# Transformer block with experts: transposes of the normed rows by DMA, and the steps around them rescheduled

## The chip, the cores and the metric

One core of a Trainium2 chip runs the whole program. The metric is the device time of one execution in microseconds; for a version it is the median of several executions.

## The reference

The input is x of shape (16, 512, 512) in float32: 16 sequences of 512 tokens of width 512. One pre-norm block is computed:

```
x = x + attention(layernorm(x))      # 16 heads of 32, causal, with projections Wqkv and Wo
x = x + ffn(layernorm(x))            # per token: a shared MLP of width 512, and 4 of 32 experts
```

The ffn has a router (sigmoid scores, groups, the four best experts), experts of width 256 that take at most 320 tokens each in the order of the tokens, and a shared silu-gated MLP of width 512 that every token passes.

## The kernel before

Every matrix product is made of float16 pieces: an operand is split into a high half and a low half (what the high half leaves over), and a product is three matmuls, high x high, low x high, high x low (`product`, lines 220 to 222).

The program has two parts. The first goes through the 16 sequences; the second through the 32 experts and is not touched. The first part is a software pipeline of **turns** 0 to 17. Turn i makes q, k and v of sequence i, the attention of sequence i-1, and the output projection, second norm, router and shared MLP of sequence i-2, and it prepares the first norm of sequence i+1. Turns 2 to 14 hold all of that; turn 15 has no next sequence, turn 16 no projections and turn 17 no attention.

A turn is a list of 126 **slots**. Each engine walks through the slots in order and issues what its own part of the plan has for that slot: PE (matmuls), ACT (exponentials, copies, norms), DVE (maxima, low halves, statistics, routing) and POOL (triangular masks, low halves of q and k, the scales of the norms, scatter DMAs). The engines are tied by semaphores alone, so a slot is a place in an order and not a length of time; a slot in which an engine has nothing takes none of its time. What stands where is written by hand: `GROUPS` (line 60) gives the order of the dense products, mostly four pieces (slots) to a group, and `Plan` (line 90) derives other slots from the ends of the groups.

In each quarter of 30 slots one of the four head groups of the attention is done: ten fills of transposed scores (`scores_T`, line 605) followed by exponentials on ACT (`exp`, line 739), triangular masks on POOL (`triangles`, line 1243, at slots 11 and 20 of the quarter), the denominators turned by PE (`denominators`, line 630, at slot 21), their copy on ACT (slot 22), and the product of probabilities and values (`values`, line 647, at slot 24), which VectorE multiplies by the inverses (slot 27). The fills of plain scores for the maxima and sums (`scores`, `maxima`, `sums`) lie at the slots of `S_AT`.

Both layer norms work on four tiles of 128 tokens. DVE makes mean and variance; POOL turns them into a scale and a shift (`scales`, lines 1222 to 1227); ACT applies them (`norm`, line 723). For a product the features must lie on the partitions, so each normed tile is **transposed on PE** by four float32 transposes into a PSUM bank (kind `xT`, line 557, for the first norm, kind `x2T`, line 568, for the second). From there ACT copies the high half (line 690) and DVE the low half (line 1043) into `xT`, which serves both norms in turn. In `GROUPS` the x2T groups stand between the v groups and the xT groups between the down products.

```
          + [("v", 0, 4)] + [g for t in range(1, TT) for g in (("v", t, 4), ("x2T", t - 1, 1))]
          + [("x2T", TT - 1, 1), ("router", 0, 4)]
          + [(w, j, 4) for j in range(IB) for w in ("gate", "up")]
          + [("down", 0, 4), ("xT", 0, 1), ("xT", 1, 1), ("down", 1, 4), ("xT", 2, 1), ("xT", 3, 1)]
```

In slots: x2T at 57, 62, 67 and 68, the router at 69 to 72, the gates and ups at 73 to 104, the down products from 105, xT at 109, 110, 115 and 116. The second norm is applied at slots 15, 19, 23 and 27, the statistics of the first norm at 90, 93, 96 and 99, its scale two slots later, and it is applied at 100, 102, 104 and 106.

SP issues the DMAs in program order (`turn`, line 457): the maxima of a head group into the stacked q (`place_maxima`, line 426), the normed rows to DRAM for the experts (line 467), the stacks of q and k (`stack`, line 405), the load of the next x (`load_next`, line 446, into the buffer that also holds the second norm), residuals and stores. A wait in that list holds up all that stands behind it. POOL issues the scatter DMAs of the routing records (`scatter`, line 1252), every third slot from 61.

Of the kernel before, what the change touches and what calls it, by code (L numbers as in the profile page):

```python
# [61 lines left out]
          + [("v", 0, 4)] + [g for t in range(1, TT) for g in (("v", t, 4), ("x2T", t - 1, 1))]  # L62
          + [("x2T", TT - 1, 1), ("router", 0, 4)]
          + [(w, j, 4) for j in range(IB) for w in ("gate", "up")]
          + [("down", 0, 4), ("xT", 0, 1), ("xT", 1, 1), ("down", 1, 4), ("xT", 2, 1), ("xT", 3, 1)]
# [3 lines left out]
            + [g for t in range(TT) for g in (("xT", t, 1), ("none", 0, 2))])  # L69

GROUPS_1 = ([g for m in range(HG) for w in ("q", "k") for g in ((w, m, 4), ("none", 0, 4))]
            + [g for t in range(TT) for g in (("v", t, 4), ("none", 0, 5))] + [("none", 0, 9)] + [("xT", t, 1) for t in range(TT)])

GROUPS_16 = ([("none", 0, 4)] + [g for t in range(TT) for g in (("out", t, 4), ("none", 0, 1))] + [("pos", 0, 1), ("none", 0, 2)]
             + [g for t in range(TT) for g in (("x2T", t, 1), ("none", 0, 1))] + [("router", 0, 4)]
# [4 lines left out]
GROUPS_17 = ([("out", t, 4) for t in range(TT)] + [("none", 0, 4)] + [("x2T", t, 1) for t in range(TT)] + [("router", 0, 4)]  # L80
# [4 lines left out]
COUNT = {"xT": TT, "q": 2 * HG, "k": 2 * HG, "v": TT, "out": TT, "x2T": TT, "router": 1, "gate": 2 * IB, "up": 2 * IB,  # L85
# [6 lines left out]
class Plan:  # L92

    def __init__(self, groups, slots, route_pace, route_now, route_late, scatters, scores=None, stats=(90, 93, 96, 99)):
# [6 lines left out]
        self.scale2 = {ends["out", t] + 2: t for t in range(TT) if ("out", t) in ends}  # L101
        self.qlo = {ends[w, g] + 2: (w, g) for g in range(HG) for w in PROJ[0:2] if (w, g) in ends}
# [16 lines left out]
        self.ln1 = {slot + 10 - t: t for t, slot in enumerate(stats)}  # L119

# [52 lines left out]
def schedule(i):  # L173
# [3 lines left out]
    for kind, n, pieces in plan_of(i).groups:  # L177
        if kind in PROJ:
            here, s = whole or i < BATCH, i
        elif kind == "xT":  # L180
            here, s = whole or i + 1 < BATCH, i + 1
# [134 lines left out]
def sequences(nc, a, c, ps, begin, ahead):  # L316
    with ExitStack() as ctx:
# [10 lines left out]
        for n in ("xT", "v", "out", "x2T", "router", "pos", "down"):  # L328
# [3 lines left out]
        xT_ready, v_ready, x2T_ready = sem("xT_ready"), sem("v_ready"), sem("x2T_ready")  # L332
# [3 lines left out]
        xT_hi, x2T_hi, hT_hi, h_ready = sem("xT_hi"), sem("x2T_hi"), sem("hT_hi"), sem("h_ready")  # L336
# [37 lines left out]
        def bank_wait(eng, kind, m, s):  # L374
# [9 lines left out]
            elif kind == "x2T":  # L384
                eng.wait_ge(x2T_ready, s * TT + m + 1)
# [14 lines left out]
        def score_group(i, back, hg, proj, attn):  # L400
            if back:
                return (i - 1, hg) if attn else None
            return (i, hg) if proj else None

# [8 lines left out]
        def _(sp):  # L413
# [32 lines left out]
            def load_next(i, fin):  # L446
                b = i - 2
                sp.wait_ge(done["xT"], (i + 1) * TT)
                if fin:
                    sp.wait_ge(x2n_stored, (b + 1) * 16)  # L450
                for t in range(TT):
                    if fin:
                        sp.wait_ge(done["x2T"], b * TT + t + 1)
                    sp.dma_start(c["xin"][:, t, :], x_v[i + 1][:, t, :]).then_inc(xin_loaded[t], 16)

            def turn(i, par, proj, attn, fin, nxt):
# [15 lines left out]
                if nxt:  # L472
                    load_next(i, fin)
                if in_first(i):
# [7 lines left out]
                if fin:  # L482
                    store(b, 0)
                if proj:
# [38 lines left out]
        def _(pe):  # L523
# [10 lines left out]
            def dense(i, slot, groups, before):  # L534
# [23 lines left out]
                elif kind in ("q", "k"):  # L558
                    if k == 0 and kind == "q" and m == 0:
                        pe.wait_ge(xT_ready, (s + 1) * TT)  # L560
# [4 lines left out]
                elif kind == "x2T":  # L565
# [3 lines left out]
                elif kind == "router":  # L569
                    pe.wait_ge(x2T_ready, s * TT + k + 1)  # L570
                    for j in range(DK):
                        last = product(pe, bank[:, k * E:(k + 1) * E], both(c["xT"], ALL, j, slice(k * P, (k + 1) * P)),
                                       both(c["rwT"], ALL, j, ALL), j == 0, j == DK - 1)
                elif kind in ("gate", "up"):
                    w = c["sgT"] if kind == "gate" else c["suT"]
                    last = product(pe, bank[:, :], both(w, ALL, k, blk), both(c["xT"], ALL, k, ALL), k == 0, k == DK - 1)
# [104 lines left out]
        def _(act):  # L681
            def copies(par, slot, groups):
# [5 lines left out]
                if kind in ("xT", "x2T"):  # L688
                    done_wait(act, kind, m, s)
                    act.activation(c["xT"][0][:, :, m * P:(m + 1) * P], bank[:, :].rearrange("p (k t) -> p k t", k=DK),  # L690
                                   ACT.Copy, scale=XS).then_inc(xT_hi if kind == "xT" else x2T_hi, 1)
# [89 lines left out]
            def turn(i, par, proj, attn, fin, nxt):  # L781
                plan, groups = plan_of(i), schedule(i)
                for slot in range(plan.slots):
# [11 lines left out]
                    if fin and slot in plan.ln2:  # L795
                        norm2(i - 2, plan.ln2[slot])
# [41 lines left out]
        def _(dve):  # L838
# [188 lines left out]
            def copies(slot, groups):  # L1027
# [12 lines left out]
                elif kind in ("xT", "x2T"):  # L1040
                    dve.wait_ge(xT_hi if kind == "xT" else x2T_hi, s * TT + m + 1)
                    cols = slice(m * P, (m + 1) * P)
                    dve.scalar_tensor_tensor(c["xT"][1][:, :, cols], bank[:, :].rearrange("p (k t) -> p k t", k=DK), XS,  # L1043
                                             c["xT"][0][:, :, cols], ALU.mult, ALU.subtract
# [663 lines left out]
```

## Time and profile before

| | us |
|---|---|
| median of 3 runs | 2326.51 (2326.07 to 2328.6) |
| the profiled execution | 2326.34 |
| its span, first to last instruction | 2324.6 |
| a full turn (there are 13, turns 2 to 14), as from 1007.80 to 1121.95 | 114.15 |
| turns 15, 16, 17 | 110.5, 90.8, 52.1 |
| the experts, from 1910 on | 414 |
| busy in the span: PE, ACT, DVE, POOL | 2163.0, 1599.2, 1515.0, 1036.2 |

Durations in the text are of the profiled execution. The span leaves out what lies ahead of the first instruction and behind the last, 1.7 us. Engines in the rows: PE is TensorE, PEld its weight loads, DVE is VectorE, ACT is ScalarE, POOL is GpSimd, SPq the queue of SyncE. A row names the line of the code, the operation, and the tiles as output<-input; the tile `xT` stands for the transposed rows of both norms, `x2n` for the normed rows and the loaded x.

### The profile page before, as it was taken

How to read it: one execution, taken by the hardware profiler on the slowest of the kernel's cores; microseconds unless marked ns; L12 is line 12 of the kernel's file. 1: busy time of each engine (PE TensorE's matmuls, PEld its weight loads, DVE VectorE, ACT ScalarE, POOL GpSimd, SP SyncE). 2: the span in 40 equal slices, each digit the busy share in tenths (PEclk: the TensorE clock that was granted, in tenths of full speed). 3: DMA queues.
4: the chain of work that ended last, by engine and by line, in shares of the span. 5: the costliest groups of instructions: out<-in, count | busy, mean ns of one | idle time of the engine just before them, and what ended most of it. 6: DMA issues, size and time to landing. Idle time of an engine off the chain costs nothing. (4 is left out here: it accounts for less than half of the span.)

```text
span 2324.6 us, 42103 instructions
## 1 busy us (share of the span) xinstructions
PE 2163.0 (93%) x13964; PEld 1125.3 (48%) x13964; DVE 1515.0 (65%) x5010; ACT 1599.2 (69%) x3889; POOL 1036.2 (45%) x1496
## 2 busy tenths in 40 slices
PE   7779999999999999999999999999998877999997
PEld 3334444444444444444444444444444435666664
DVE  5654767676666666666676767676667665767664
ACT  5457787868686868686777777777777524666664
POOL 4223144343434344444444343434343635777785
PEclk9889999999999999999999999999999998999998
DMA  7022222222222222222222222222212026999996
GB/s 238 15 70 62 59 68 66 69 68 66 74 62 69 69 62 68 64 65 64 65 65 65 65 65 64 65 65 65 65 47 83 29 100 182 248 247 249 243 249 126
DMA packets 158361, 222.39 MB, mean 96 GB/s; under 512 B 37824, under 2 KB 91168, under 8 KB 158144
## 3 DMA queue, kind: packets, MB, share of 16 engines
q1 hardware_dynamic: 128512, 176.79, 25.4%
q0 software_dynamic: 28672, 42.12, 8.9%
q8 instruction: 111, 1.82, 0.3%
q10 hardware_dynamic: 960, 0.79, 0.1%
q14 instruction: 106, 0.87, 0.1%
HBM read 112.65 MB, written 56.46 MB: 73 GB/s over the span
## 5 line engine op out<-in xcount | busy, mean ns | idle before, releaser
L764 ACT ACTIVATE junk<-junk,nmax 128x512 f32<-128x512 f32 x960 | 541.1, 576 | 144.1 <-DVE nmax L1072 142.4
L1072 DVE CUSTOM_DVE_ANT_0 junk<-scores,maskrow 128x512 f32<-128x512 f32 (+3 forms) x1024 | 464.4, 486 | 208.2 <-PE scores L600 188.0
L754 ACT ACTIVATE probs<-scores_T 128x512 f32<-128x512 f32 x640 | 376.9, 606 | 55.0 <-PE scores_T L617 54.7
L1248 POOL TENSOR_SCALAR_AFFINE_SELECT probs<-probs 128x256 f32<-128x256 f32 x512 | 195.1, 417 | 329.3 <-ACT probs L754 328.9
L1256 POOL DMA_INDIRECT slots_dram<-rec,idx x256 | 263.9, 1031 | 112.7 <-issue 80.3
L600 PE MATMUL scores<-stack_k,stack_q 96*128 96x512 f16 (+3 forms) x1024 | 248.9, 304 | 36.9 <-DVE nmax L1072 34.8
L617 PE MATMUL scores_T<-stack_q,stack_k 97*128 97x512 f16 (+3 forms) x1024 | 246.7, 303 | 30.7 <-ACT probs L754 29.5
L1241 POOL TENSOR_TENSOR split_q<-glu,split_q 128x512 f16<-128x512 f32 x64 | 76.3, 1192 | 384.9 <-ACT split_q L701 384.9
L764 ACT ACTIVATION_READ_ACCUMULATOR junk<-junk,nmax 128x1 f32 x960 | 204.9, 213 | 0.0
L220 PE MATMUL dense<-xT_hi,wqkv_hi 128*128 128x512 f16 x512 | 196.5, 384 | 1.5 <-DVE xT_lo L1043 1.5
L221 PE MATMUL dense<-xT_lo,wqkv_hi 128*128 128x512 f16 x512 | 195.6, 382 | 0.0
L222 PE MATMUL dense<-xT_hi,wqkv_lo 128*128 128x512 f16 x512 | 195.4, 382 | 0.0
L617 PEld LDWEIGHTS scores_T<-stack_q,stack_k 97*128 97x128 f16 x1024 | 93.0, 98 | 173.1 <-ACT probs L754 87.0
L1351 POOL DMA_INDIRECT out<-ex_y,ex_sidx x96 | 153.2, 1596 | 43.6 <-issue 25.6
L600 PEld LDWEIGHTS scores<-stack_k,stack_q 96*128 96x128 f16 x1024 | 96.2, 98 | 147.4 <-DVE nmax L1072 55.0
L1043 DVE SCALAR_TENSOR_TENSOR xT_lo<-dense,xT_hi 128x512 f16<-128x512 f32 x128 | 87.9, 690 | 114.6 <-ACT xT_hi L690 114.6
L1331 POOL DMA_INDIRECT ex_xg<-x2n_dram,ex_gidx x96 | 129.0, 1344 | 72.6 <-PE scores L1376 35.8
L626 PE MATMUL o_ps<-probs,v 128*32 128x512 f32 (+3 forms) x2048 | 151.1, 435 | 3.0 <-POOL probs L1248 2.7
L701 ACT ACTIVATE glu<-dense,bqk 128x512 f32<-128x512 f32 x128 | 90.5, 707 | 68.4 <-PE dense L222 67.8
L1223 POOL TENSOR_SCALAR mv<-mv 128x1 f32<-128x1 f32 x128 | 29.9, 234 | 230.7 <-DVE mv L856 229.1
L220 PE MATMUL dense<-sdT_hi,hT_hi 128*128 128x512 f16 x256 | 97.5, 381 | 17.8 <-DVE hT_lo L1064 17.6
L719 ACT ACTIVATE glu<-dense 128x512 f32<-128x512 f32 x64 | 38.7, 605 | 107.9 <-PE dense L222 107.8
(292 smaller groups left out, 5433.5 us busy)
## 6 DMA issues: line engine op xcount, KB each, us to landing
stack_q<-split_q SPq DMA_DIRECT2D x384, 64.0 KB, 2.0
stack_k<-split_k SPq DMA_DIRECT2D x372, 64.0 KB, 2.2
out<-xres SPq DMA_DIRECT2D x67, 256.0 KB, 3.1
x2n<-in_x SPq DMA_DIRECT2D x64, 256.0 KB, 3.7
xres<-in_x SPq DMA_DIRECT2D x64, 256.0 KB, 3.0
x2n_dram<-x2n SPq DMA_DIRECT2D x16, 1024.0 KB, 4.3
stack_q<-in_W_gate SPq DMA_DIRECT2D x16, 512.0 KB, 3.6
stack_q<-in_W_up SPq DMA_DIRECT2D x16, 512.0 KB, 5.4
```

The source lines that it names most:

```text
L220: pe.matmul(out, w[0], x[0], start=start, stop=False)
L221: pe.matmul(out, w[0], x[1], start=False, stop=False)
L222: return pe.matmul(out, w[1], x[0], start=False, stop=stop)
L600: last = pe.matmul(bank[:, at:at + cols], c["stack_q"][0:SROWS, hg, h, qt * P:(qt + 1) * P], c["stack_k"][0:SROWS, hg, h, 0:cols], start=T ...
L617: last = pe.matmul(bank[:, at:at + cols], c["stack_k"][0:SROWS + 1, hg, h, kt * P:(kt + 1) * P], c["stack_q"][0:SROWS + 1, hg, h, kt * P:k ...
L626: last = pe.matmul(bank[h * HD:(h + 1) * HD, kt * P:SEQ], loaded(kt, h), c["probs"][:, h, PCOL[kt]:PCOL[kt] + n], start=kt == 0, stop=kt = ...
L754: act.activation(to, at, ACT.Exp, scale=SCALE / (QS * QS)).then_inc(exp_done, 1)
L764: last = act.activation(x, x, ACT.Exp, scale=-1.0, bias=c["nmax"][:, hg % 2, m:m + 1], accum_out=c["sums"][:, hg % 2, m:m + 1])
L1072: last = dve.tensor_tensor_reduce(out=c["junk"][:, JUNK_AT[f], at:at + cols], in0=ps["scores"][f % 2][:, at:at + cols], in1=c["maskrow"][: ...
L1248: last = pool.affine_select(out=blk, in_=blk, compare_op=ALU.is_ge, fill=0.0, base=0, pattern=[[0, 2], [1, P]], channel_multiplier=-1)
L1256: pool.indirect_dma_start(out=a["slots"], out_offset=bass.IndirectOffsetOnAxis(ap=c["idx"][:, t, k:k + 1], axis=0), in_=c["rec"][:, t, k, ...
L1351: pool.indirect_dma_start(out=to, out_offset=bass.IndirectOffsetOnAxis(ap=e_["sidx"][q][:, ch:ch + 1], axis=0), in_=of, in_offset=None, co ...
```

## The change

Both norms' rows are split into halves before they are transposed, and DMAs on SP's queue transpose them; PE no longer does, but for the first sequence. ACT copies the high half of a normed tile from SBUF into a staging row, DVE makes the low half beside it (`row_hi`, `row_lo` for the first norm, `row2_hi`, `row2_lo` for the second), and four DMAs of 128 x 1024 float16 values each write the halves transposed. The staging rows lie in the buffers of the split q and k (first norm) and of the hidden layer (second norm), whose layouts change for that. The second norm gets a transposed buffer of its own, `x2T`. POOL applies the second norm in place of ACT. The statistics of the first norm move from slots 90 to 99 to slots 69 to 78, its application with them to 79, 81, 83 and 85. The denominators and their copy move from slots 21 and 22 of a quarter to 23 and 24. The slots of the transposes stay empty, two of the four of the xT ahead of the first down product. SP loads the next x ahead of the third quarter's maxima, where it stood behind the stacks. The ring for POOL's DMA descriptors takes 4096 bytes of a partition.

```diff
@@ GROUPS (the other lists likewise)
-          + [("v", 0, 4)] + [g for t in range(1, TT) for g in (("v", t, 4), ("x2T", t - 1, 1))]
-          + [("x2T", TT - 1, 1), ("router", 0, 4)]
+          + [("v", 0, 4)] + [g for t in range(1, TT) for g in (("v", t, 4), ("none", 0, 1))]
+          + [("none", 0, 1), ("router", 0, 4)]
           + [(w, j, 4) for j in range(IB) for w in ("gate", "up")]
-          + [("down", 0, 4), ("xT", 0, 1), ("xT", 1, 1), ("down", 1, 4), ("xT", 2, 1), ("xT", 3, 1)]
+          + [("none", 0, 2), ("down", 0, 4), ("down", 1, 4), ("none", 0, 2)]
@@ Plan
-    def __init__(self, groups, slots, route_pace, route_now, route_late, scatters, scores=None, stats=(90, 93, 96, 99)):
+    def __init__(self, groups, slots, route_pace, route_now, route_late, scatters, scores=None, stats=(69, 72, 75, 78)):
...
+        self.hi2 = {slot + 1: t for slot, t in self.ln2.items()}
+        self.lo2 = {slot + 2: t for slot, t in self.ln2.items()}
...
+        self.hi1 = {slot + 1: t for slot, t in self.ln1.items()}
+        self.lo1 = {slot + 2: t for slot, t in self.ln1.items()}
...
-DEN_SLOT = {base + 21: q for q, base in enumerate(QUARTER)}
+DEN_SLOT = {base + 23: q for q, base in enumerate(QUARTER)}
...
-READ_SLOT = {base + 22: q for q, base in enumerate(QUARTER)}
+READ_SLOT = {base + 24: q for q, base in enumerate(QUARTER)}
@@ SP
             def load_next(i, fin):
                 b = i - 2
-                sp.wait_ge(done["xT"], (i + 1) * TT)
+                if in_first(i):
+                    sp.wait_ge(done["xT"], TT)
+                else:
+                    sp.wait_ge(x_rows, i * TT)
...
+            def turn_x(s):
+
+                sp.wait_ge(done["v"], s * TT)
+                for t in range(TT):
+                    sp.wait_ge(x_rows, (s - 1) * TT + t + 1)
+                    sp.dma_start(turned("xT", t), x_row(t), transpose=True).then_inc(x_turned, 16)
+
+            def turn_x2(b):
+
+                need(sp, gu_done, b * 2 * IB)
+                for t in range(TT):
+                    sp.wait_ge(x2_rows, b * TT + t + 1)
+                    sp.dma_start(turned("x2T", t), x2_row(t), transpose=True).then_inc(x2_turned, 16)
...
                     sp.dma_start(x2n_v[b], c["x2n"][:, :, :]).then_inc(x2n_stored, 16)
+                    turn_x2(b)
+                if nxt and not in_first(i):
+                    load_next(i, fin)
                 if attn:
                     place_maxima(i - 1, 2)
                 if proj and not in_first(i):
                     stacks(i)
...
                 if attn:
                     place_maxima(i - 1, 3)
+                if nxt and not in_first(i):
+                    turn_x(i + 1)
@@ PE
                     if k == 0 and kind == "q" and m == 0:
-                        pe.wait_ge(xT_ready, (s + 1) * TT)
+                        if in_first(s):
+                            pe.wait_ge(xT_ready, TT)
+                        else:
+                            pe.wait_ge(x_turned, s * TT * 16)
...
-                elif kind == "x2T":
-                    pe.wait_ge(ln2_normed, s * TT + m + 1)
+                elif kind == "router":
+                    if k == 0:
+                        pe.wait_ge(x2_turned, (s + 1) * TT * 16)
                     for j in range(DK):
-                        last = pe.transpose(bank[:, j * P:(j + 1) * P], c["x2n"][:, m, j * P:(j + 1) * P], ident)
@@ ACT
+            def row_hi(s, t):
+                if t == 0:
+                    act.wait_ge(stacked[0], s * STACK_DMAS * 16)
+                act.wait_ge(ln1_normed, s * TT + t + 1)
+                act.activation(x_row(t)[:, 0:D], c["xin"][:, t, :], ACT.Copy, scale=XS).then_inc(x_rows_hi, 1)
+
+            def row2_hi(s, t):
+                if t == 0:
+                    need(act, done["down"], s * TT)
+                act.wait_ge(ln2_normed, s * TT + t + 1)
+                act.activation(x2_row(t)[:, 0:D], c["x2n"][:, t, :], ACT.Copy, scale=XS).then_inc(x2_rows_hi, 1)
...
-                    if fin and slot in plan.ln2:
-                        norm2(i - 2, plan.ln2[slot])
+                    if nxt and slot in plan.hi1:
+                        row_hi(i + 1, plan.hi1[slot])
+                    if fin and slot in plan.hi2:
+                        row2_hi(i - 2, plan.hi2[slot])
@@ DVE
+            def row2_lo(s, t):
+                dve.wait_ge(x2_rows_hi, s * TT + t + 1)
+                hi, lo = x2_row(t)[:, 0:D], x2_row(t)[:, D:2 * D]
+                dve.scalar_tensor_tensor(lo, c["x2n"][:, t, :], XS, hi, ALU.mult, ALU.subtract).then_inc(x2_rows, 1)
@@ POOL
+            def norm2(s, t):
+                pool.wait_ge(rstd2_ready, (s * TT + t + 1) * 3)
+                pool.tensor_scalar(c["x2n"][:, t, :], c["xres"][:, t, :], c["mv2"][:, t, 1:2], c["mv2"][:, t, 0:1],
+                                   ALU.mult, ALU.add).then_inc(ln2_normed, 1)
...
                     if fin and slot in plan.scale2:
                         scales2(i - 2, plan.scale2[slot])
+                    if fin and slot in plan.ln2:
+                        norm2(i - 2, plan.ln2[slot])
@@ kernel
-    nc = _bacc.Bacc("TRN2", target_bir_lowering=False, num_devices=1)
+    nc = _bacc.Bacc("TRN2", target_bir_lowering=False, num_devices=1, dynamic_dma_scratch_size=4096)
```

## Rows read from the trace of the kernel before

**Rows 1.** Windows view: busy us (and count) of each engine, clock, DMA share, GB/s.

```profile
1007.80:1121.95 114.15, 109.45 (x699) 53.74 (x698) 76.12 (x282) 85.76 (x227) 46.72 (x80) 1.00 0.23 66
1656.60:1767.10 110.50, 107.19 (x683) 52.15 (x681) 71.02 (x273) 82.16 (x221) 41.48 (x68) 1.00 0.21 57
```

**Rows 2.** Waits of PE, 1007.8 to 1121.95: total us, times, longest.

```profile
PE dense L220 <- DVE hT_lo L1064: 1.4, 2, 0.7
PE scores_T L617 <- ACT probs L754: 1.2, 4, 0.4
PE scores_T L637 <- ACT probs L754: 1.2, 1, 1.2
PE scores L600 <- DVE nmax L1072: 0.8, 1, 0.8
```

**Rows 3.** Waits of PE in turn 15, 1656.6 to 1767.1.

```profile
PE scores_T L637 <- ACT probs L754: 1.7, 2, 1.2
...
PE scores_T L617 <- ACT probs L754: 0.5, 2, 0.4
```

**Rows 4.** Timeline of PE at an x2T slot: start us, us, instruction.

```profile
1026.06 0.38 PE L222 MATMUL dense<-wqkv_hi,xT_lo 128*128 128x512 f16 x1
1026.28 0.60 PE L568 MATMUL dense<-ident,x2n 128*128 128x128 f32 x4
1026.72 0.38 PE L220 MATMUL dense<-wqkv_hi,xT_hi 128*128 128x512 f16 x1
```

**Rows 5.** Groups by line, whole run: busy us, mean ns of one, idle before.

```profile
L1241 POOL TENSOR_TENSOR split_q<-glu,split_q 128x512 f16<-128x512 f32 x64 | 76.3, 1192 | 384.9 <-ACT split_q L701 384.9
...
L690 ACT ACTIVATE xT_hi<-dense 128x512 f16<-128x512 f32 x128 | 75.9, 597 | 39.7 <-PE dense L557 38.0 <-PE dense L568 0.8
...
L725 ACT ACTIVATE x2n<-xres,mv 128x512 f32<-128x512 f32 x64 | 51.6, 806 | 11.8 <-POOL mv L1227 11.8
...
L1064 DVE TENSOR_TENSOR hT_lo<-glu,hT_hi 128x512 f16<-128x512 f32 x64 | 43.9, 686 | 22.3 <-ACT hT_hi L735 22.1
...
L735 ACT ACTIVATE hT_hi<-glu 128x512 f16<-128x512 f32 x64 | 40.0, 625 | 7.7 <-DVE glu L1054 7.7
```

**Rows 6.** Timeline of POOL, third quarter's triangles and a scale of the second norm.

```profile
1037.86 1.49 POOL L1248 TENSOR_SCALAR_AFFINE_SELECT probs<-probs 128x256 f32<-128x256 f32 x4 [10.93 <-ACT probs L754]
1039.50 0.99 POOL L1256 DMA_INDIRECT slots_dram<-rec,idx  x1 [0.15 <-issue]
1040.80 0.97 POOL L1256 DMA_INDIRECT slots_dram<-rec,idx  x1 [0.30 <-issue]
...
1043.71 1.73 POOL L1248 TENSOR_SCALAR_AFFINE_SELECT probs<-probs 128x256 f32<-128x256 f32 x4 [0.66 <-ACT probs L754]
...
1098.11 0.24 POOL L1223 TENSOR_SCALAR mv<-mv 128x1 f32<-128x1 f32 x1 [1.15 <-DVE mv L856]
...
1099.10 0.27 POOL L1227 TENSOR_SCALAR mv<-mv 128x1 f32<-128x1 f32 x1
```

**Rows 7.** Timeline of PE, the third quarter's product.

```profile
1047.04 2.36 PE L626 MATMUL o_ps<-probs,v 128*32 128x512 f32 x32
```

**Rows 8.** Timeline of SP's queue: start, us of issue, count.

```profile
1039.96 2.55 SPq L430 DMA_DIRECT2D stack_q<-nmT  x4
1070.92 8.19 SPq L409 DMA_DIRECT2D stack_q<-split_q  x12
...
1114.21 0.38 SPq L467 DMA_DIRECT2D x2n_dram<-x2n  x1
1131.19 2.40 SPq L430 DMA_DIRECT2D stack_q<-nmT  x4
```

**Rows 9.** DMA issues: count, KB each, median us to landing.

```profile
out<-xres SPq DMA_DIRECT2D x67, 256.0 KB, 3.1
```

**Rows 10.** Timeline of ACT in turn 17.

```profile
1873.16 0.81 ACT L725 ACTIVATE x2n<-xres,mv 128x512 f32<-128x512 f32 x1 [1.99 <-POOL mv L1227]
...
1878.11 0.28 ACT L711 ACTIVATE sig<-dense 128x128 f32<-128x128 f32 x1 [1.32 <-PE dense L222]
```

More of the change, by code:

```diff
@@ L78 @@
              + [g for t in range(TT) for g in (("down", t, 4), ("none", 0, 3))])
-GROUPS_17 = ([("out", t, 4) for t in range(TT)] + [("none", 0, 4)] + [("x2T", t, 1) for t in range(TT)] + [("router", 0, 4)]
+GROUPS_17 = ([("out", t, 4) for t in range(TT)] + [("none", 0, 4 + TT)] + [("router", 0, 4)]
              + [(w, j, 4) for j in range(2) for w in ("gate", "up")] + [("pos", 1, 1)]
@@ L83 @@
 PROJ = ("q", "k", "v")
-COUNT = {"xT": TT, "q": 2 * HG, "k": 2 * HG, "v": TT, "out": TT, "x2T": TT, "router": 1, "gate": 2 * IB, "up": 2 * IB,
+COUNT = {"xT": TT, "q": 2 * HG, "k": 2 * HG, "v": TT, "out": TT, "router": 1, "gate": 2 * IB, "up": 2 * IB,
          "pos": 1, "down": TT}
@@ L327, in sequences @@
         done = {"q": qk_done, "k": qk_done, "gate": gu_done, "up": gu_done}
-        for n in ("xT", "v", "out", "x2T", "router", "pos", "down"):
+        for n in ("xT", "v", "out", "router", "pos", "down"):
             done[n] = sem(n + "_done")
         x1_ready, gate_used, pos_used = sem("x1_ready"), sem("gate_used"), sem("pos_used")
-        xT_ready, v_ready, x2T_ready = sem("xT_ready"), sem("v_ready"), sem("x2T_ready")
+        xT_ready, v_ready = sem("xT_ready"), sem("v_ready")
+        x_rows_hi, x_rows, x_turned = sem("x_rows_hi"), sem("x_rows"), sem("x_turned")
+        x2_rows_hi, x2_rows, x2_turned = sem("x2_rows_hi"), sem("x2_rows"), sem("x2_turned")
         qk_read, qk_split = sem("qk_read"), sem("qk_split")
@@ L403, in score_group, with x_row, x2_row, turned @@
             return (i, hg) if proj else None
+        def x_row(t):
+            return c["rows_" + ("q", "k")[t // 2]][:, t % 2, :, :].rearrange("p h n -> p (h n)")
+        def x2_row(t):
+            return c["rows_h"][:, t, :, :].rearrange("p h n -> p (h n)")
+        def turned(name, t):
+            return c[name + "_both"][:, :, :, t * P:(t + 1) * P].rearrange("p h k t -> p (h k) t")
         def stack(eng, name, n, half):
@@ L564, in dense @@
                     last = product(pe, bank[:, :], both(c["xT"], ALL, k, blk), both(c["wqkv"], ALL, k, slice(2 * D, 3 * D)), k == 0, k == DK - 1)
-                elif kind == "x2T":
-                    pe.wait_ge(ln2_normed, s * TT + m + 1)
+                elif kind == "router":
+                    if k == 0:
+                        pe.wait_ge(x2_turned, (s + 1) * TT * 16)
                     for j in range(DK):
-                        last = pe.transpose(bank[:, j * P:(j + 1) * P], c["x2n"][:, m, j * P:(j + 1) * P], ident)
[L569 to L572, printed above, removed]
+                        last = product(pe, bank[:, k * E:(k + 1) * E], both(c["x2T"], ALL, j, slice(k * P, (k + 1) * P)),
                                        both(c["rwT"], ALL, j, ALL), j == 0, j == DK - 1)
@@ L575, in dense @@
                     w = c["sgT"] if kind == "gate" else c["suT"]
-                    last = product(pe, bank[:, :], both(w, ALL, k, blk), both(c["xT"], ALL, k, ALL), k == 0, k == DK - 1)
+                    last = product(pe, bank[:, :], both(w, ALL, k, blk), both(c["x2T"], ALL, k, ALL), k == 0, k == DK - 1)
                 elif kind == "pos":
@@ L687, in copies @@
                 bank = ps["dense"][at]
-                if kind in ("xT", "x2T"):
+                if kind == "xT":
                     done_wait(act, kind, m, s)
                     act.activation(c["xT"][0][:, :, m * P:(m + 1) * P], bank[:, :].rearrange("p (k t) -> p k t", k=DK),
-                                   ACT.Copy, scale=XS).then_inc(xT_hi if kind == "xT" else x2T_hi, 1)
+                                   ACT.Copy, scale=XS).then_inc(xT_hi, 1)
                 elif kind in ("q", "k"):
@@ L1171, in turn @@
                         statistics1(i + 1, plan.stat1[slot])
+                    if nxt and slot in plan.lo1:
+                        row_lo(i + 1, plan.lo1[slot])
+                    if fin and slot in plan.lo2:
+                        row2_lo(i - 2, plan.lo2[slot])
                 chain["turn"] += chain["links"]
```

41 lines of the change are left out of this document (23 added, 18 removed).

## The prediction

> **What bounds the kernel now.** I read the windows view by turn first. In the steady state a turn takes 114.15 us and PE is busy for 109.45 of them, ACT for 85.76, DVE for 76.12 and POOL for 46.72, at a granted clock of 1.00 [rows 1]. There are 13 such turns, 2 to 14, so a microsecond of PE time in a turn is worth about 13 us. Then I read PE's waits over one turn. They name 4.6 us: 1.4 for the second half of the hidden layer, 1.2 for the exponentials ahead of scores_T, 1.2 for the exponentials ahead of the denominator transposes, 0.8 for the row maxima ahead of scores [rows 2]. So PE is nearly the bound by itself, and what else holds it is ACT, directly or through DVE, never a DMA.
>
> Turn 15 is a ready-made trial of a third of the change. It has no next sequence, so its four xT slots are empty, and it has no first norm, no xT copies and no statistics late in the turn. It takes 110.50 us, 3.65 less [rows 1], and in its waits the hidden-layer wait is gone and that for scores_T has fallen from 1.2 to 0.5 [rows 3].
>
> **The change, part by part.**
>
> (a) *Transposes off PE.* Four transposes of one tile take 0.44 us of PE's stream: they start at 1026.28 and the next matmul starts at 1026.72 [rows 4]. A full turn has eight such groups, four x2T and four xT: 8 x 0.44 = 3.5 us. Nothing on PE replaces them, and an empty slot takes no time on PE. Gain 3.5.
>
> (b) *First norm and xT copies away from the end of the MLP.* The norm was due at slots 100 to 106, between the exponentials and the last hidden-layer copy, and the xT copies at 109 to 116. Now the statistics are due at 69 to 78, the norm at 79 to 85 and the copies at 80 to 87, where ACT and DVE have slack. Turn 15 prices it: 3.65 less the 4 x 0.44 = 1.76 of its xT transposes is 1.9 us. The two empty slots ahead of the down products give nothing more by themselves, since only one scores_T fill lies in them. Gain 1.9; bounds 0 and 2.6, that being the hidden-layer wait plus the scores_T wait of rows 2.
>
> (c) *Denominators two slots later.* PE stands still for 1.2 us in the second quarter of the heads until the last exponentials are done [rows 2]; turn 15 adds 0.5 for the fourth [rows 3]. Two dense pieces of three matmuls and a scores fill now run first, seven starts 0.22 us apart [rows 4], 1.5 us, which covers the wait; but the probability-value product follows one slot later and waits for GpSimd's triangles of the same exponentials. The copy of the denominators moves with them, and VectorE's multiplication stays three slots behind it. I take 1.2; bounds 0 and 1.7.
>
> (d) *ACT and DVE.* The second norm on ACT goes, 0.806 us four times. The high halves are now copied out of SBUF: the nearest row with that source and shape is the hidden-layer copy, 0.625 against 0.597 from PSUM, eight times. ACT becomes 3 us lighter per turn. The low halves stay at 0.69 us, as the hidden layer's subtraction [rows 5]. The 0.8 us wait for the row maxima at the router stays: two x2T copies leave DVE there and two of the new statistics come. I take 0; bounds a gain of 0.8 and a loss of 0.5.
>
> (e) *Second norm on GpSimd.* No row shows a wide one-input operation there. Bounds: 0.75 us (two of the four triangle selects that take 1.49, each of 256 columns) and 1.19 us (the wide two-input subtraction) [rows 5, 6]. I take 1.19, which is nearest in shape. Between slots 13 and 27 GpSimd then has four times 2.5 us (1.3 for the scale [rows 6], 1.2 for the norm) besides the triangles. The norm of tile 1 comes ahead of the second triangles there and makes them about 1.2 us later; PE's product is 2 us away. Behind a late norm stands ACT's copy of that row, and behind this the exponentials' sums; ACT may wait 1 to 2 us at that place, out of the 28 us that it is idle in a turn [rows 1]. On PE's path: 0.
>
> (f) *Triangles behind the earlier scales.* This is the new wait that I expect. GpSimd runs its list in order: triangles, scatter DMAs every third slot (1.3 us each with their gap), and now three scales (1.3 us each, before at slots 92 to 101) between the two triangle calls of the third quarter. Now the first call starts at 1037.86 and the second at 1043.71, when its exponentials arrive, ending at 1045.44; PE's product starts at 1047.04 [rows 6, 7]. With (c) and the x2T half of (a), 1.2 + 1.8, all of this moves ahead by 3 us: the first call ends near 1036, three scales and three scatters are 7.8 us, so the second call runs from about 1043.8 to 1045.3, and PE would arrive at 1044. Loss 1.3; bounds 0 and 3.5 (a late statistics on DVE, or slower scatters).
>
> (g) *DMA transposes.* 124 transposing DMAs of 256 KB on SP's queue, eight in a full turn. No row shows one. Bounds of the issue: 0.6 us, what SP takes for any DMA here, and 4.9 us, from which on they would be late. The first four stand behind the x2n store, at 1114.6, and ahead of the moved load of the next x and of place_maxima for the third quarter, at 1131.19 [rows 8]: 16.6 us. Those maxima are ready at slot 47 and used at slot 60, 13 slots of 0.9 us; less 2.4 of issue [rows 8], some 3 of landing and what the turn gets shorter, 5 us are to spare; with 2 us of loads taken off, (16.6 + 5 - 2) / 4 = 4.9. The last four lie in the gap from 1042.5 to 1070.9 [rows 8], with 28 us. Landing: from 3.1 us, the store of as many bytes [rows 9], later behind the 1 MB store of x2n in the same queue. The router comes 40 of the turn's 126 slots after the last row is due, and q of the next turn 39, over 30 us each, so the landing is hidden. If that cover were gone, PE would stand still for the excess once per set. I take 0 in a full turn.
>
> (h) *The last two turns.* In turn 17 nothing covers the chain from the norm to the router. Before, the last norm starts at 1873.16 and the router's exponential at 1878.11 [rows 10]. Now: 1.2 norm, 0.6 and 0.7 for the halves, issue 0.6 to 1.2, landing 3.1 behind the 1 MB store, router 1.3: about 1882, a loss of 4 (bounds 2 and 14). Turn 16 takes 90.8 us (the table above) for 126 slots, 0.72 each, and has nine slots, 6.5 us, from its last norm to its router, for about the same chain less the router: 1.5 lost net of its x2T (bounds -2 and 6). Turns 0 and 1 are not PE-bound at their ends: 0. The expert part is not touched; the smaller ring for GpSimd's DMAs I cost at 0, since few are in flight at a time.
>
> **The sum.** Full turn: -3.5 - 1.9 - 1.2 + 1.3 = -5.3, times 13 = -69. Turn 15: -1.8 - 1.2 = -3. Turns 16 and 17: +5.5. Together -66.5. The profiled execution took 2326.3 us (span 2324.6), 0.2 under the median of 2326.5: **2260 us**.
>
> **The rivals.**
>
> *SP's queue becomes the bound; slower than before.* Place: the four x2 transposes ahead of place_maxima of the third quarter. Each microsecond of issue over 4.9 costs 4 us of PE per turn, 14 times; the gain of 66 is eaten at 4.9 + 66 / 56 = 6.1 us each. At 7.5 us: 14 x 10.4 - 66 = +80, 2406 us. For it: no row shows this form, and it handles 2-byte elements. Against it: 256 KB land in 3.1 us in other forms, so the issue alone would have to take twice as long as a whole transfer of that size. Chance 0.06. The Trainium skill's VectorE: DVE Perf Modes, section The three transpose paths, gives 1309 ns for a 128x128 transpose by DMA against 390 on TensorE, and its rules prefer TensorE. An estimate from that figure, if time went with the eight blocks of a row tile, is 10.5 us for one of these DMAs, and by the same sum 14 x 22.4 - 66 = +248, some 2575 us; no row here shows one.
>
> *GpSimd's queue becomes the bound.* (f) at its upper end and (e) late too: 2.5 us more in each full turn, 2260 + 33 = 2293. For it: GpSimd issues in order. Against: it is busy for only 46.72 of 114.15 us. Chance 0.13.
>
> *ACT sets the pace.* The waits of (b) and (c) come back elsewhere, half of their 3.1: 2260 + 20, and the router's wait grows by 0.5: 2287. Chance 0.09.
>
> *Nothing new waits.* (f) is 0, (c) and (d) are at their good ends, and (b) is 2.6: a full turn falls by 8.6, 2217; half of that way, 2238. Chance 0.12.
>
> *The change does less than its words.* The words say that the first norm moves to later slots; the diff moves its statistics from 90 to 69. The transposes do leave PE, so (a) holds in any case: without the rest, 2326 - 46 - 2 + 5 = 2284. It lies with the ACT case.
>
> **How the numbers follow.** My forecast has 0.60; its own range, with (f) and (c) at moderate errors, is 2246 to 2276. With the good case at 2238 and the GpSimd and ACT cases up to 2290 the range is 2236 to 2291; outside are the queue case and the far ends. A measurement can tell about 0.2% (5 us) from no change. Faster: 0.91; same: 0.02, where costs and gains happen to meet; slower: 0.07.
>
> **What would show it.** (a) no identity matmuls of x2n after the first four tiles, and a turn near 109 us in PE's period. (b) the hidden-layer wait gone. (c) the denominator wait gone. (f) a new wait of PE, the product of the third quarter on GpSimd's triangles, 1 to 1.5 us once per turn. (g) SP issues of a few us and no wait of PE on a DMA in a full turn. (h) a wait of PE of 4 to 6 us at the router of turn 17. Wrong would be a turn over 112 us, or PE waiting for nmT or for the turned rows in full turns.

## The result and the profile after

The changed kernel takes **2286.75 us** (median of 4 runs, 2284.66 to 2296.01) beside 2326.95 us for the kernel before on the same chip: a ratio of 0.9834, 95% interval 0.9806 to 0.9863. The forecast was 2260, so the gain is 40 us where 66 were expected. The profiled execution took 2284.78 us, its span 2283.1 us.

The windows of two neighbouring full turns and of turn 15 answer to [rows 1]. Columns are as there.

```profile
944.40:1056.10 111.70, 106.89 (x667) 50.80 (x665) 75.88 (x281) 83.85 (x222) 50.56 (x84) 0.98 0.35 86
1056.10:1166.10 110.00, 105.19 (x666) 50.47 (x666) 75.83 (x281) 83.81 (x221) 50.36 (x84) 1.00 0.35 88
...
1609.40:1716.70 107.30, 105.33 (x667) 50.32 (x665) 71.29 (x272) 79.38 (x214) 44.92 (x72) 1.00 0.28 70
```

Full turns no longer have one length: from turn 5 on they alternate between some 111.6 and 110.0 us, with equal counts of instructions and equal waits, and the granted clock differs (0.98 and 1.00). PE's busy time has fallen by 4.3 us at full clock. PE's waits over the first of the two turns answer to [rows 2]:

```profile
PE o_ps L660 <- POOL probs L1314: 3.3, 1, 3.3
PE scores_T L651 <- ACT probs L800: 0.8, 4, 0.3
PE scores L634 <- DVE nmax L1129: 0.7, 2, 0.4
```

The waits at the hidden layer and at the denominators are gone. One has come: the third quarter's product (L660) stands 3.3 us for GpSimd's triangles, over twice the largest of [rows 2]. The timeline of POOL at that place answers to [rows 6] (the scales after the first, and two scatters, are left out):

```profile
1007.73 1.49 POOL L1314 TENSOR_SCALAR_AFFINE_SELECT probs<-probs 128x256 f32<-128x256 f32 x4 [8.16 <-ACT probs L800]
1009.31 0.24 POOL L1284 TENSOR_SCALAR mv<-mv 128x1 f32<-128x1 f32 x1
1009.64 0.57 POOL L1286 TENSOR_TENSOR mv<-mv,half 128x1 f32<-128x1 f32 x1
1010.30 0.31 POOL L1288 TENSOR_SCALAR mv<-mv 128x1 f32<-128x1 f32 x1
1011.00 1.08 POOL L1322 DMA_INDIRECT slots_dram<-rec,idx  x1 [0.39 <-issue]
...
1016.73 1.53 POOL L1322 DMA_INDIRECT slots_dram<-rec,idx  x1 [0.43 <-issue]
1018.28 1.96 POOL L1314 TENSOR_SCALAR_AFFINE_SELECT probs<-probs 128x256 f32<-128x256 f32 x4
```

Between the two triangle calls GpSimd has no idle time but the gaps of its own issues: three scales and three scatters fill 1009.31 to 1018.28, 8.97 us. The timeline of PE shows the other side, the last dense matmul and the product [rows 7]:

```profile
1016.61 0.38 PE L224 MATMUL dense<-x2T,sgT_lo 128*128 128x512 f16 x1
1020.29 1.38 PE L660 MATMUL o_ps<-probs,v 128*32 128x512 f32 x8 [3.31 <-POOL probs L1314]
```

The windows around the stall in this turn, and then around the same stall in the next, show what makes the turns unequal:

```profile
1016.00:1020.00 4.00, 0.98 (x7) 0.36 (x4) 3.93 (x18) 1.59 (x3) 3.52 (x6) 1.00 0.34 63
1020.00:1024.00 4.00, 3.71 (x32) 1.37 (x32) 0.23 (x2) 0.00 (x0) 3.00 (x6) 0.61 0.37 68
...
1128.00:1132.00 4.00, 0.69 (x8) 0.13 (x6) 3.84 (x17) 1.30 (x2) 3.49 (x5) 1.00 0.36 68
1132.00:1136.00 4.00, 4.00 (x40) 1.71 (x41) 0.25 (x1) 0.88 (x2) 3.08 (x5) 1.00 0.46 72
```

After a stall of the same length the granted clock falls to 0.61 of full speed over 4 us in the one turn, and stays at 1.00 in the other. The turn with the drop is 1.6 us longer.

SP's queue in this turn, with the new transposes, answers to [rows 8]:

```profile
969.65 0.39 SPq L495 DMA_DIRECT2D x2n_dram<-x2n  x1
970.14 7.30 SPq L482 DMA_TRANSPOSE x2T<-hT  x4
977.55 2.11 SPq L468 DMA_DIRECT2D x2n<-in_x  x4
...
1017.38 3.50 SPq L475 DMA_TRANSPOSE xT<-split_q  x2
1027.44 2.69 SPq L475 DMA_TRANSPOSE xT<-split_k  x2
1042.65 9.07 SPq L420 DMA_DIRECT2D stack_q<-split_q  x12
```

Four x2T transposes issue in 7.30 us, 1.8 each. The xT ones issue in 1.2 to 1.3 us each; their two rows also hold waits for the next row. The next entry of the queue starts 12.5 us after the last transpose, and PE waits for no DMA in this turn.

The other loss is at the end. First PE's waits over turns 16 and 17, then, in turn 17, SP's queue and PE's first router matmul:

```profile
PE dense L222 <- DMA x2T<-hT: 18.2, 2, 14.3
```

```profile
1817.90 0.44 SPq L315 DMA_DIRECT2D stack_k<-in_W_down  x1
1828.97 0.38 SPq L495 DMA_DIRECT2D x2n_dram<-x2n  x1
1829.45 7.31 SPq L482 DMA_TRANSPOSE x2T<-hT  x4
```

```profile
1838.72 0.19 PE L222 MATMUL dense<-rwT_hi,x2T 128*128 128x32 f16 x1 [14.26 <-DMA x2T<-hT]
```

The store of x2n waits for the last norm, and all four transposes are queued behind it, though GpSimd had the first three norms done by 1825.6. From the store to the router are 9.8 us, 7.3 of them the four issues.

**The ledger**, against before, in the two profiled executions: turns 2 to 14 -46.6 us, turn 15 -3.2, turn 16 +5.5, turn 17 to its last down product +8.2, the experts' part -4.9 and turns 0 and 1 -0.6: -41.6, as the spans say (2324.6 to 2283.1).

### The profile page after: what moved, and what is told of

The parts are those of the page before. It is cut to its first block and busy times, and to the rows that moved or that the text cites. A ratio compares the mean times of both kernels' runs of the same rounds, so it can differ in the third digit from the quotient of the medians.

```text
span 2283.1 us, 41171 instructions
## 1 busy us (share of the span) xinstructions
PE 2112.4 (93%) x13468; PEld 1074.8 (47%) x13468; DVE 1507.9 (66%) x5010; ACT 1566.2 (69%) x3825; POOL 1092.9 (48%) x1560
## 5 line engine op out<-in xcount | busy, mean ns | idle before, releaser
L810 ACT ACTIVATE junk<-junk,nmax 128x512 f32<-128x512 f32 x960 | 533.8, 562 | 133.3 <-DVE nmax L1129 131.3
L660 PE MATMUL o_ps<-probs,v 128*32 128x512 f32 (+3 forms) x2048 | 163.8, 464 | 46.8 <-POOL probs L1314 45.7
L222 PE MATMUL dense<-xT,wqkv_hi 128*128 128x512 f16 x512 | 196.8, 384 | 1.5 <-DVE xT L1091 1.5
L223 PE MATMUL dense<-xT,wqkv_hi 128*128 128x512 f16 x512 | 195.7, 382 | 0.0
L224 PE MATMUL dense<-xT,wqkv_lo 128*128 128x512 f16 x512 | 195.5, 382 | 0.0
L810 ACT ACTIVATION_READ_ACCUMULATOR junk<-junk,nmax 128x1 f32 x960 | 190.5, 198 | 0.0
L1419 POOL DMA_INDIRECT out<-ex_y,ex_sidx x96 | 160.7, 1674 | 47.0 <-issue 29.2
L1399 POOL DMA_INDIRECT ex_xg<-x2n_dram,ex_gidx x96 | 116.9, 1218 | 71.1 <-PE scores L1444 40.2
L660 PEld LDWEIGHTS o_ps<-probs,v 128*32 128x32 f32 x2048 | 63.5, 115 | 156.4 <-issue 93.0
L1307 POOL TENSOR_TENSOR split_k<-glu,split_k 128x512 f16<-128x512 f32 x64 | 75.5, 1180 | 79.7 <-ACT split_k L735 79.7
L1096 DVE SCALAR_TENSOR_TENSOR glu<-glu,dense 128x512 f32<-128x512 f32 x64 | 43.6, 681 | 103.7 <-ACT glu L753 103.7
```

The costliest lines, as they stand in the source:

```text
L222: pe.matmul(out, w[0], x[0], start=start, stop=False)
L223: pe.matmul(out, w[0], x[1], start=False, stop=False)
L224: return pe.matmul(out, w[1], x[0], start=False, stop=stop)
L660: last = pe.matmul(bank[h * HD:(h + 1) * HD, kt * P:SEQ], loaded(kt, h), c["probs"][:, h, PCOL[kt]:PCOL[kt] + n], start=kt == 0, stop=kt = ...
L810: last = act.activation(x, x, ACT.Exp, scale=-1.0, bias=c["nmax"][:, hg % 2, m:m + 1], accum_out=c["sums"][:, hg % 2, m:m + 1])
L1419: pool.indirect_dma_start(out=to, out_offset=bass.IndirectOffsetOnAxis(ap=e_["sidx"][q][:, ch:ch + 1], axis=0), in_=of, in_offset=None, co ...
```

## The experiments

The theory to be tested: most of the missing gain is the product's wait behind scales and scatters, with the clock that it costs; the rest is the order of SP's queue in the last turns. The rivals: the wait is only passed on, since ACT or DVE sets the pace; GpSimd's second norm is at fault; the earlier first norm matters more than either. Every run compares with the kernel before on its own chip (2327.0 to 2327.6 us).

| run | edit of | us | ratio to before, 95% |
|---|---|---|---|
| e1_scatter_late | after | 2236.79 | 0.9611, 0.9598 to 0.9624 |
| e2_stats_late | after | 2366.28 | 1.0174, 1.0160 to 1.0188 |
| e3_den_early | after | 2317.05 | 0.9953, 0.9938 to 0.9969 |
| e4_norm2_act | after | 2296.29 | 0.9871, 0.9856 to 0.9887 |
| e5_tail_first | after | 2290.35 | 0.9827, 0.9810 to 0.9844 |
| e6_down_now | after | 2295.61 | 0.9857, 0.9842 to 0.9872 |
| e8_split_tail | e5, and e1 with other slots | **2224.02** | 0.9554, 0.9541 to 0.9567 |
| e9_late_act | e1 and e4 | 2239.89 | 0.9619, 0.9604 to 0.9633 |
| e10_den_clean | e8 | 2247.30 | 0.9660, 0.9644 to 0.9676 |
| e11_down_clean | e8 | 2229.44 | 0.9581, 0.9565 to 0.9597 |
| e12_stats_clean | e8 | 2357.24 | 1.0136, 1.0119 to 1.0152 |

The changed kernel's own four runs lie 11 us apart, and the ranges of e4, e5 and e6 overlap theirs; by the time alone these three cannot be told from it.

**e1: the scatters out of the way.**

```diff
-PLAN = Plan(..., {0: range(61, 109, 3)})
+PLAN = Plan(..., {0: range(81, 113, 2)})
```

> The sixteen token scatters of a turn stand at slots 81, 83, ... 111 in place of 61, 64, ... 106, so none is queued on GpSimd between the two triangle calls of the third quarter; nothing else moves. Theory (TensorE's third-quarter product waits 3.3 us for triangles that stand behind three scales and three scatters, and the stall then costs some 1.6 us of granted clock in every second turn): the product's wait goes to under 0.5 us, the clock stays at 1.00 in every full turn, turns become 107 to 108 us, and the time falls by 13 x 3.4 + 7 x 1.6, about 45 to 55 us, to some 2235. Rival (the wait is only passed on: ScalarE or VectorE set the pace and a wait of the same size comes elsewhere in the turn): 0 to 15 us gained, with a new PE wait of 2 to 3 us in each turn. Rival (scatters now late hold up the second norm on GpSimd): a wait at the DMA that turns x2T.

Measured: 2236.79 us, 50 less than the changed kernel. In the windows view a full turn is 106.80 us at full clock, and its waits hold no product (second fence):

```profile
921.40:1028.20 106.80, 105.25 (x667) 50.44 (x666) 75.30 (x281) 83.76 (x222) 50.93 (x84) 1.00 0.38 90
```

```profile
PE scores_T L651 <- ACT probs L800: 0.8, 4, 0.3
PE scores L634 <- DVE nmax L1129: 0.7, 2, 0.4
```

So nothing was passed on: the waits on ACT and DVE are those of the changed kernel, no longer, and neither engine sets the pace. POOL's busy time is the same too (50.9 us); it was the order of its queue, not its load. In three turns (4, 8 and 11) the fourth quarter's product now waited instead, 1.7 us, as the scatters stood around its triangles.

**e4 and e9: the second norm back on ScalarE**, on the changed kernel and on e1.

```diff
 # ACT's slot loop; removed from POOL's
+                    if fin and slot in plan.ln2:
+                        norm2(i - 2, plan.ln2[slot])
```

> The second norm is applied by ScalarE again and not by GpSimd; the transposes by DMA and all slots stay. Theory (GpSimd's second norms lie far from the triangles that TensorE waits for): within 5 us of the changed kernel, the product's wait still 3.3 us. Rival (GpSimd's load as a whole sets the wait): the product's wait falls below 1.5 us and the time by 20 us or more. Rival (ScalarE sets the pace): 10 us or more slower, with PE waits on ScalarE.

> The scatters in the late slots of the first run, and the second norm applied by ScalarE again. Theory (GpSimd's second norms take no time of TensorE's path, and what the same edit cost on the changed kernel, 9.5 us, was the clock after the product's stall in more of the turns): with the stall gone, within 5 us of the first run (2237). Rival (ScalarE's 2.7 us more a turn are on the path): 10 us or more slower than the first run, with longer PE waits on ScalarE.

Measured: e4 2296.29, 9.5 slower than the changed kernel and outside the 5 us expected, with the product's wait still at 3.3 to 3.4 us. Two windows of e4:

```profile
729.90:842.50 112.60, 108.01 (x666) 50.91 (x665) 75.33 (x281) 86.36 (x225) 47.52 (x80) 0.97 0.36 85
842.50:952.80 110.30, 105.33 (x666) 50.35 (x665) 74.55 (x281) 86.40 (x225) 47.05 (x80) 1.00 0.35 87
```

Five turns in a row were of the first kind (112.7 to 113.0 us); the waits of the two differ by 0.5 us, and those of the shorter turn are the longer ones. With the stall taken away (e9) the same edit costs 3.1 us, and the intervals of e1 and e9 overlap. The move to GpSimd is worth next to nothing here, and neither is it the cause of the wait.

**e3 and e10: the denominators two slots earlier**, on the changed kernel and on e8.

```diff
-DEN_SLOT = {base + 23: q for q, base in enumerate(QUARTER)}
+DEN_SLOT = {base + 21: q for q, base in enumerate(QUARTER)}
...
-READ_SLOT = {base + 24: q for q, base in enumerate(QUARTER)}
+READ_SLOT = {base + 22: q for q, base in enumerate(QUARTER)}
```

> The denominators' product and its read stand two slots earlier again, as in the kernel before. Theory (they waited 1.2 us a turn for ScalarE and no longer do): if that wait lies ahead of the product's wait in the turn, the turn loses 1.2 us at one place and the longer wait on GpSimd does not take it back: 10 to 22 us slower. Rival (two slots change nothing, since ScalarE is lighter now): within 4 us, and no PE wait on ScalarE at the denominators.

> The best version so far (scatters at 54 to 68 and 83 to 97, transposes of the last two turns first; 2224 us, every full turn 106.6 us at a clock of 1.00), with the denominators back at the earlier slots. Theory (their move is worth the wait that it takes away, and the rest of the 30 us that the same edit cost on the changed kernel was the clock): a PE wait of 1.1 to 1.2 us a turn for the exponentials comes back, full turns of 107.7 to 108, 15 to 20 us slower than 2224. Rival (with the stall gone ScalarE is in time): within 4 us. Rival (the clock falls after this wait as well): 30 us or more slower.

Measured: e3 30.3 us slower than the changed kernel, beyond the 10 to 22; e10 23.3 slower than e8, above the 15 to 20. In e10 every turn from 3 to 14 takes 108.0 or 108.1 us, against 106.6 to 106.9 in e8 from turn 4 on, at a clock of 1.00 in the one read. Its waits of PE over one turn:

```profile
PE scores_T L674 <- ACT probs L803: 1.1, 2, 0.6
PE scores_T L654 <- ACT probs L803: 0.8, 4, 0.3
PE scores L637 <- DVE nmax L1132: 0.7, 2, 0.4
```

The two slots are worth 1.5 us a turn. The rest of e3's 30 went with the clock: its turns were 112.8 to 114.4 us long, and those read had a clock of 0.97 or 0.98.

**e2 and e12: the first norm's statistics back at slots 90 to 99**, on the changed kernel and on e8.

```diff
-    ..., stats=(69, 72, 75, 78)):
+    ..., stats=(90, 93, 96, 99)):
```

> The first norm's statistics go back to slots 90, 93, 96, 99 (from 69 to 78 they put three scales on GpSimd ahead of the third quarter's triangles). Theory: the product's wait of 3.3 us and the clock drop go, and the wait at the end of the hidden layer that the change had taken away comes back at 1 to 2.6 us a turn, so each turn gains 1 to 3 us and the time falls by 15 to 40 us, to some 2257. Rival (the early first norm is what the change's gain rests on): the time goes up by 10 us or more.

> The same best version, with the first norm's statistics back at slots 90 to 99. Theory (late rows put SyncE's four transposes ahead of the next turn's row maxima and ScalarE's norm ahead of the late exponentials; the two waits of the run on the changed kernel, 6 us on stack_q and 3.6 more on the exponentials, come again): turns of 114 us or more, 100 us or more slower than 2224. Rival (that loss came from GpSimd, where the late scales met the scatters): at most 40 us slower, without waits for stack_q.

Measured: e2 2366.28, **79.5 us slower** than the changed kernel where my theory had 15 to 40 faster. The product's wait did go (0.2 us in a turn), but SP's queue of e2 shows what came instead:

```profile
1080.27 5.69 SPq L475 DMA_TRANSPOSE xT<-split_q  x2
1086.95 3.32 SPq L475 DMA_TRANSPOSE xT<-split_k  x2
1090.38 9.04 SPq L420 DMA_DIRECT2D stack_q<-split_q  x12
1099.46 0.58 SPq L435 DMA_DIRECT2D out<-xres  x1
1100.10 2.47 SPq L441 DMA_DIRECT2D stack_q<-nmT  x4
```

The late rows' transposes now end 0.1 us ahead of the stacks, with no slack in the queue, and the row maxima behind them (nmT, L441) come late for PE. With the scatters out of the way (e12) the loss is larger still, 133 us over e8, so it was not GpSimd's. PE's waits over the whole of e12, and then of e8:

```profile
PE scores_T L654 <- ACT probs L803: 74.1, 114, 1.7
PE scores_T L654 <- DMA stack_q<-nmT: 44.1, 16, 4.4
```

```profile
PE scores_T L654 <- ACT probs L803: 25.3, 73, 1.6
...
PE scores_T L654 <- DMA stack_q<-nmT: 3.2, 3, 2.9
```

49 us more behind ScalarE's exponentials and 41 more behind SP's queue; the mean clock falls from 0.980 to 0.968, by an estimate (1.2% of 2300 us) some 28 more. Together 118 of the 130.6 us between the spans.

**e6 and e11: the two empty slots back behind the first down product**, on the changed kernel and on e8.

```diff
-          + [("none", 0, 2), ("down", 0, 4), ("down", 1, 4), ("none", 0, 2)]
+          + [("down", 0, 4), ("none", 0, 2), ("down", 1, 4), ("none", 0, 2)]
```

> The two empty slots go back from ahead of the first down product to behind it. Theory (the hidden layer is ready in time once its wait for the copies of xT is gone, so the slots cover nothing): within 4 us of the changed kernel, no wait of more than 0.5 us at the first down product. Rival (the slots cover VectorE's last piece of the hidden layer): a PE wait for hT of 0.5 to 1.5 us in each turn, 7 to 20 us slower.

> The same best version, with the two empty slots behind the first down product. Theory (the slots move no work of TensorE; on the changed kernel a part of the 9 us was a wait for the row maxima of the next turn, up to 1.2 us in ten turns, the rest clock): 0 to 10 us slower than 2224, waits for stack_q from nmT. Rival (the slots are worth nothing): within 3 us and no such wait.

Measured: 8.9 us slower than the changed kernel, with waits for nmT that come to 8.0 us in ten places and no wait for the hidden layer; on e8 5.4 us slower, with intervals that overlap, and waits for nmT in turns 3 to 14 of 2.2 us in four places (e8 has 0.2 in one). The slots are worth 0 to 5 us, and not for the hidden layer's sake.

**e5 and e8: the end, and all together.** The first diff is e5's; e8 has it with the second.

```diff
+                if fin and not proj:
+                    turn_x2(b)
+                if fin:
...
+                    sp.dma_start(x2n_v[b], c["x2n"][:, :, :]).then_inc(x2n_stored, 16)
+                if fin and proj:
+                    turn_x2(b)
                 if fin and not attn:
...
                         load_expert(sp, a, ahead["raw"][e], e, ahead["w_loaded"][e])
-                if fin:
...
-                    sp.dma_start(x2n_v[b], c["x2n"][:, :, :]).then_inc(x2n_stored, 16)
-                    turn_x2(b)
```

```diff
-PLAN = Plan(..., {0: range(61, 109, 3)})
+PLAN = Plan(..., {0: (*range(54, 70, 2), *range(83, 99, 2))})
```

> In the last two turns the four transposes of x2T stand on SyncE's queue ahead of the store of x2n and of the experts' weight loads; the full turns stay. Theory (TensorE's waits of 4.2 us in turn 16 and 14.3 us in turn 17 for x2T come from the store and six loads of 512 KB queued ahead of the transposes): the two waits fall to about 1 and 5 us, and the time by 5 to 13 us. Rival (the rows of the last norm are late themselves, and the queue is hidden): within 3 us, the waits unchanged.

> The scatters stand at slots 54 to 68 and 83 to 97, so that none is queued between the two triangle calls of the third or of the fourth quarter, and the last two turns transpose ahead of the store and the loads. Theory (scatters in late slots made the fourth quarter's product wait 1.7 us in three turns; the tail's queue as in the run of it alone): all full turns come to 106.7 us, the product's wait is under 0.5 us everywhere, and the time is 2220 to 2232 us. Rival (the scatters at slots 54 to 68 find their indices not ready, and GpSimd stands still ahead of the third quarter's triangles): a wait at the third quarter's product of 1 us or more, 2240 us or more.

Measured in e5, PE's wait and SP's queue in turn 17:

```profile
PE dense L222 <- DMA x2T<-hT: 9.7, 2, 9.1
```

```profile
1834.94 10.05 SPq L482 DMA_TRANSPOSE x2T<-hT  x4
1845.04 0.58 SPq L492 DMA_DIRECT2D x2n_dram<-x2n  x1
```

The waits fell from 18.2 to 9.7 us, and the stretch from turn 16 to the end from 566.4 to 560.8 us. Turn 17 keeps 9.1 us where I expected about 5: now the rows themselves are late. SP waits for them ahead of each transpose; GpSimd starts the last norm at 1841.59, VectorE ends its low half at 1843.73, the last transpose is issued by 1844.99 and PE goes on at 1846.98. The time did not fall (2290.35), because seven of its full turns took 112.6 or 112.7 us, the one read with the same waits and a clock of 0.97: turns 3 to 14 cost 13 us more than in the changed kernel, which hides an edit of this size. In e8, without the stall, the edit counts: its last stretch is 558.1 us against e1's 564.7. The scatters' new slots also free the fourth quarter, and all turns from 4 to 15 lie between 106.6 and 106.9 us:

```profile
1024.10:1130.70 106.60, 105.11 (x667) 50.44 (x666) 75.15 (x281) 83.58 (x221) 50.49 (x84) 1.00 0.36 91
```

e8 beats both kernels: 4.5% under before and 63 us under the changed one.

## Why the prediction was right in sign and wrong in size

The changed kernel is faster, and inside the range. The sum put a full turn at 108.8 us; turns 2 to 14 average 110.7. Of the signs of being wrong that the prediction named, one came in one turn: turn 3 took 112.1 us, over its 112. In full turns PE waited neither for nmT nor for the turned rows.

- **(a), (b), (c): right, and slightly small.** Without the new wait (e8) a full turn is 106.6 us, 7.5 under before, where the three terms gave 6.6. PE's busy time fell by 4.3 us where (a) had 3.5. The hidden layer's wait (1.4) and 0.4 of that for scores_T went, 1.8 where (b) took 1.9. The denominators' 1.2 went as (c) took it; e10 prices them at 1.5. The two empty slots, taken at nothing in (b), are worth 0 to 5 us by e6 and e11.
- **(b) as a term that the others can do without: wrong.** Its bounds were 0 and 2.6 us a turn, and the last rival let (a) hold without it, at 2284. With the early norm alone undone, a turn is some 10 us longer (e12), since the slack that (g) found for the xT transposes is there only for early rows, and ScalarE's share of the norm falls among the late exponentials.
- **(f): the step that failed, by its size.** Place, cause and order were as forecast; 1.3 us was taken, 3.3 came. The prediction had 7.8 us for three scales and three scatters and 1.5 for the triangles; the trace has 8.97 and 1.96, which makes 1.6 of the 2.0 us missed ([rows 6] already had 1.73 for the second triangle call). The 7.8 was six times 1.3, from a scatter behind a scatter and a scale by itself; a scatter behind a scale has a gap of 0.4 us and 1.1 to 1.5 us of its own. Second, a clock drop follows the stall in part of the turns, and goes with the stall (the turns read in e1 and e8 are at 1.00): turns 3 to 14 average 110.95 us where an undisturbed one with the same waits takes 110.0. That 0.95 us a turn was in no term. Together 2.9 us a turn more than forecast, 35 us in twelve turns; the 0.9 a turn that (a) to (c) gave beyond their terms, and turn 2, which has no stall (107.6 us, 8.2 under before), give 14 of it back. That leaves 22 of the 25 us by which the two spans missed the sum; (h) adds 8, and the experts' part takes 5 off. That the time still fell inside the range is in part luck: without these 14 and 5 us, which no term had, it would have been over 2300.
- **(e), (d): right for the path.** The second norm takes 0.77 us on GpSimd, near the lower bound, not the 1.19 taken, and in full turns nothing is gained by taking it off GpSimd (e4, e9). ScalarE became 1.9 us a turn lighter by its busy time, not 3. The wait for the row maxima stays at 0.7. The row is from the groups view:

```profile
L1300 POOL TENSOR_SCALAR x2n<-xres,mv 128x512 f32<-128x512 f32 x64 | 49.1, 768 | 6.5
```

- **(g): right in full turns.** The issue is 1.2 to 2.2 us a transpose in the turn shown and 3.3 at most in the run, within 0.6 to 4.9, and PE waits for no DMA in turns 2 to 14. By these rows the estimate of 10.5 us, made from the 1309 ns of the Trainium skill's VectorE: DVE Perf Modes (section The three transpose paths) as if time went with the blocks, does not hold: an x2T transpose of eight blocks takes 1.8 us to issue, and x2T 4.4 us in the median from issue to landing.
- **(h): mis-sized.** Turn 17 lost 8.2 us and turn 16 5.5, against 4 and 1.5 (the terms of the chain as written, from 1873.16, come to 1881.3 at most, a loss of 3 and not 4). The chain counted one issue of 0.6 to 1.2 us after the last norm; the queue has four there, 7.3 us, as all stand behind the store. Moving them ahead gave 5.6 to 6.6 us back (e5, e8). These runs move them ahead of the weight loads too; by the trace it is the store, since the loads were issued 11 us before it, and PE went on 2.0 us after the last transpose was issued (1836.76).
- **Not foreseen:** 4.9 us less in the experts' part. The last product is followed by 11.4 us instead of 14.7 before the end; most of the rest lies ahead of the first expert's product. The smaller ring for GpSimd's DMAs, which the prediction costed at nothing, was changed back in no run, so the cause stays open.
- **The rivals.** The GpSimd rival, 2293 at a chance of 0.13, comes nearest to what happened, for its half with (f), which came near the upper bound (3.3 of 3.5); its other half, a late (e), did not come. The ScalarE rival did not come either: PE's waits on ScalarE fell from 2.4 to 0.8 us a turn. "Nothing new waits" (2238) is what e1 then reached, by taking the one new wait away. The queue rival's mechanism, transposes that make the row maxima late, came only with late rows (e2, e12) and at another place: the xT transposes ahead of the next turn's first maxima, not those of x2T ahead of the third quarter's.

## What to carry to other kernels

When work is moved to an earlier slot, write out the queue of every engine that takes a piece of it, here three tiny scales on GpSimd, and price the sequence from starts to starts of that mix, not from pieces of other mixes. A term can be worth little by itself and still hold up another: ask of each part what happens if it alone is undone. On a kernel whose bound engine stalls once per turn, take that stall out first, and then compare; smaller edits are drowned by the clock until then.

## What the runs showed of the hardware

The same stall of 3.3 us had three prices: turns of 110.0, 111.6 and 112.6 us, with equal waits. In the windows of e5 around such a stall (the first row holds it) the granted clock falls to half, which is the lower of its two levels (1.2 of 2.4 GHz), and rises again:

```profile
801.00:805.00 4.00, 0.69 (x5) 0.20 (x8) 3.21 (x13) 0.65 (x2) 3.81 (x7) 0.75 0.38 72
805.00:809.00 4.00, 4.00 (x33) 1.31 (x26) 0.00 (x0) 0.00 (x0) 2.87 (x5) 0.50 0.32 59
809.00:813.00 4.00, 4.00 (x18) 1.72 (x17) 2.24 (x7) 2.87 (x6) 3.09 (x4) 0.89 0.02 1
```

What decides between the three is not settled here; edits that changed nothing near the stall (e4, e5) changed how many turns had which. With waits of 1.1 us a turn (e10) turns 3 to 14 all took 108.0 or 108.1 us.
